# The first layer's root product moved from the first edge stage to the second, with the features copied by ScalarE and the message products one group behind

**Profiler page.** The page is one execution under the profiler, slowest core; times in us unless marked ns, Lnnn a source line. Parts: engine busy times, 40 slices in busy tenths (PEclk is TensorE's granted clock), DMA queues, the critical chain, the costliest instruction groups (busy, mean ns, idle before and its releaser), DMA issues. The chain is left out here.

```text
span 1545.5 us, 28584 instructions
## 1 busy us (share of the span) xinstructions
PE 1235.7 (80%) x6480; PEld 856.4 (55%) x6480; DVE 1060.2 (69%) x3345; ACT 486.0 (31%) x1080; POOL 1142.9 (74%) x1188
## 2 busy tenths in 40 slices
PE   4788888799888576666666677669999999999996
PEld 2455555466556355545543333337777777777775
DVE  4788888888777499999985555435555555555555
ACT  1222222122222011011010101015666666666666
POOL 6777777777777577777777777757777777777774
PEclk9899999999999799999995555559999999999998
DMA  8777777778886666666654454434555555555553
GB/s 164 197 201 200 201 207 205 200 221 250 231 229 195 186 167 153 160 156 153 158 128 127 121 133 121 102 102 129 157 157 156 155 159 154 155 154 153 161 152 91
DMA packets 286237, 255.13 MB, mean 165 GB/s; under 512 B 175903, under 2 KB 230072, under 8 KB 286196
## 3 DMA queue, kind: packets, MB, share of 16 engines
q0 software_dynamic: 43840, 76.88, 22.2%
q1 hardware_dynamic: 146028, 74.99, 19.8%
q10 hardware_dynamic: 96328, 102.81, 19.2%
HBM read 151.62 MB, written 102.70 MB: 165 GB/s over the span
## 5 line engine op out<-in xcount | busy, mean ns | idle before, releaser
L653 POOL DMA_INDIRECT item_b<-maxima,index_b x392 | 383.8, 979 | 129.2 <-issue 107.9
L809 POOL DMA_INDIRECT item_n<-maxima,node_index x392 | 377.6, 963 | 130.8 <-issue 115.5
L360 POOL DMA_INDIRECT item<-in_x,index x392 | 379.7, 969 | 123.4 <-issue 117.4
L848 PEld LDWEIGHTS pre<-root,c 97*128 97x128 f32 (+1 forms) x784 | 197.1, 323 | 14.9 <-issue 0.8
L745 ACT ACTIVATE rows_b<-rows_tb 128x384 f32<-128x384 f32 x98 | 48.0, 490 | 466.8 <-PE rows_tb L683 466.8
L210 DVE TENSOR_TENSOR_SCAN scan_b<-bars,scan_b,messages_b 96x512 f32<-96x512 f32 (+2 forms) x97 | 123.0, 1268 | 89.6 <-PE messages_b L675 89.6
L848 PE MATMUL pre<-root,c 97*128 97x96 f32 (+1 forms) x784 | 183.4, 377 | 0.0
L667 PE MATMUL item_tb<-ident,item_b 128*96 128x128 f32 x392 | 81.3, 344 | 118.0 <-DMA item_b<-maxima,index_b 118.0
L667 PEld LDWEIGHTS item_tb<-ident,item_b 128*96 128x96 f32 x392 | 49.2, 153 | 227.2 <-DMA item_b<-maxima,index_b 201.5
L675 PE MATMUL messages_b<-feat_b,w 128*96 128x512 f32 x196 | 138.8, 798 | 37.0 <-DVE feat_b L718 37.0
L200 DVE SCALAR_TENSOR_TENSOR unused<-iota,src_col,picked 128x196 f32<-128x196 int16 x392 | 140.5, 414 | 37.0 <-PE picked L192 33.7
(11 more groups left out here) (97 smaller groups left out, 2151.2 us busy)
## 6 DMA issues: line engine op xcount, KB each, us to landing
maxima<-rows ACTq DMA_DIRECT2D x97, 384.0 KB
feat_b<-src_side SPq DMA_DIRECT2D x97, 256.0 KB, 3.1
src_side<-side ACTq DMA_DIRECT2D x97, 192.0 KB
maxima<-rows_b ACTq DMA_DIRECT2D x97, 192.0 KB
xs<-in_x SPq DMA_DIRECT2D x97, 192.0 KB, 2.5
out<-result ACTq DMA_DIRECT2D x97, 192.0 KB
src_row<-src_rows SPq DMA_DIRECT2D x98, 128.0 KB, 3.8
bars<-barred SPq DMA_DIRECT2D x97, 96.0 KB
```

Of the source, the lines that this page charges most:

```text
L360: p.indirect_dma_start(item[g.slot][0:g.parts, u, 0:D], None, x[:, :], bass.IndirectOffsetOnAxis(ap=index[g.slot][0:g.parts, u:u + 1], axi ...
L653: nc.gpsimd.indirect_dma_start(item[g.slot][0:g.parts, u, :], None, maxima_halves[:, :], bass.IndirectOffsetOnAxis(ap=index[g.slot][0:g.pa ...
L809: nc.gpsimd.indirect_dma_start(item[g.slot][0:g.parts, u, :], None, maxima[:, :], bass.IndirectOffsetOnAxis(ap=node_index[g.slot][0:g.part ...
L848: last = nc.tensor.matmul(pre2[g.pair][0:g.parts, u, :], c1[g.pair][:, u:g.width:U], root2[:, :], start=False, stop=(u == U - 1))
```

**Old kernel.**

| what | value |
|---|---|
| median of 3 runs | 1545.39 us (1541.61 to 1553.01) |
| span of the profiled execution | 1545.5 us |
| busy PE / DVE / ACT / POOL | 1235.7 / 1060.2 / 486.0 / 1142.9 us |
| POOL gather, mean of one: first, second, third stage | 969 / 979 / 963 ns, 392 of each |
| POOL waiting for a buffer that TensorE frees: first, second, third stage | 1.5 / 0.9 / 3.7 us |
| first-stage message product (L388, 512 columns), mean of one instruction | 611 ns |
| running maximum (L210), mean in the first and second stage | 1263 and 1268 ns |
| last gather of a stage, start: first, second | 504.70 / 1017.43 us |
| first gather of the next stage, start | 515.71 / 1030.42 us |

**Computes.**

```python
# N = 50000 nodes, E = 50000 edges, sorted by dst; 96 features, 32 edge attributes
def _egnn_conv(x, src, dst, edge_attr, W_msg, W_edge, W_root, b):
    msg = x[src] @ W_msg + edge_attr @ W_edge
    agg = jax.ops.segment_max(msg, dst, num_segments=x.shape[0])
    agg = jnp.where(jnp.isneginf(agg), 0.0, agg)
    return agg + x @ W_root + b

c1 = leaky_relu(_egnn_conv(X, src, dst, edge_attr, W1_msg, W1_edge, W1_root, b1))
c2 = leaky_relu(_egnn_conv(c1, src, dst, edge_attr, W2_msg, W2_edge, W2_root, b2))
out = _layernorm(X + c2, axis=-1, eps=1e-05)
```

**Change tried.** In the first stage the root product, its bias and its PSUM bank go. `feat` gets four buffers, is filled by ScalarE in place of VectorE, and is stored whole, in one DMA, as the side array (the raw source features and attributes). In the second stage TensorE starts an accumulation with the root product of the loaded features and adds the gathered maxima to it by transposes into the same bank; ScalarE adds the bias, VectorE applies the leaky ReLU. Messages have two banks in both stages, and in the second stage the product runs one group behind the arrival and the way back two groups behind.

```diff
@@ -67,6 +67,7 @@
         self.start = self.index * GROUP
         self.round = i + j // SLOTS
         self.pair_round = i * (SLOTS // 2) + j // 2
+        self.quad_round = i * (SLOTS // 4) + j // 4
 
     def back(self, n):
 
@@ -216,24 +217,21 @@
                 WIDE = D + DE
                 index = [sb(f"index{n}", [P, U], i32) for n in range(SLOTS)]
                 item = [sb(f"item{n}", [P, U, WIDE]) for n in range(SLOTS)]
-                feat = [sb(f"feat{n}", [P, GROUP]) for n in range(2)]
+                feat = [sb(f"feat{n}", [P, GROUP]) for n in range(4)]
                 scan = [sb(f"scan{n}", [D, GROUP]) for n in range(2)]
-                side = [sb(f"side{n}", [D, GROUP]) for n in range(2)]
                 rows = [sb(f"rows{n}", [P, U, 2 * D]) for n in range(2)]
                 item_t = [ps(f"item_t{n}", [P, GROUP]) for n in range(2)]
-                messages = ps("messages", [D, GROUP])
-                roots = ps("roots", [D, GROUP])
+                messages = [ps(f"messages{n}", [D, GROUP]) for n in range(2)]
                 rows_t = ps("rows_t", [P, U, D])
                 index_loaded = [sem(f"index_loaded{n}") for n in range(SLOTS)]
                 attr_loaded = [sem(f"attr_loaded{n}") for n in range(SLOTS)]
                 bars_loaded = [sem(f"bars_loaded{n}") for n in range(SLOTS)]
                 gathered = [sem(f"gathered{n}") for n in range(SLOTS)]
                 transposed, feat_ready = sem("transposed"), sem("feat_ready")
-                messages_ready, roots_ready = sem("messages_ready"), sem("roots_ready")
-                scanned, side_ready = sem("scanned"), sem("side_ready")
+                messages_ready, scanned = sem("messages_ready"), sem("scanned")
                 rows_back, rows_ready = sem("rows_back"), sem("rows_ready")
                 rows_stored = [sem(f"rows_stored{n}") for n in range(2)]
-                side_stored = [sem(f"side_stored{n}") for n in range(2)]
+                feat_stored = [sem(f"feat_stored{n}") for n in range(4)]
                 pool_step, halves_cleared = sem("pool_step"), sem("halves_cleared")
 
 
@@ -335,7 +333,8 @@
                     sp.wait_ge(zero_stored, 16)
                     for n in range(2):
                         sp.wait_ge(rows_stored[n], 16 * (GROUPS // 2))
-                        sp.wait_ge(side_stored[n], 32 * (GROUPS // 2))
+                    for n in range(4):
+                        sp.wait_ge(feat_stored[n], 16 * len(range(n, GROUPS, 4)))
 
                 @block.gpsimd
                 def _(pool):
@@ -383,14 +382,10 @@
 
                     def products(g):
                         pe.wait_ge(feat_ready, g.index + 1)
-                        if g.back(1):
-                            pe.wait_ge(scanned, g.index)
-                        nc.tensor.matmul(messages[:, 0:g.width], w1[:, :], feat[g.pair][:, 0:g.width],
+                        if g.back(2):
+                            pe.wait_ge(scanned, g.index - 1)
+                        nc.tensor.matmul(messages[g.pair][:, 0:g.width], w1[:, :], feat[g.quad][:, 0:g.width],
                                          start=True, stop=True).then_inc(messages_ready, 1)
-                        if g.back(1):
-                            pe.wait_ge(side_ready, g.index)
-                        nc.tensor.matmul(roots[:, 0:g.width], root1[:, :], feat[g.pair][0:D, 0:g.width],
-                                         start=True, stop=True).then_inc(roots_ready, 1)
 
                     def go_back(g):
 
@@ -490,11 +485,6 @@
                                             ALU.is_equal).then_inc(hot_ready, 1)
 
                     def body(g):
-                        dve.wait_ge(transposed, g.index + 1)
-                        if g.back(2):
-                            dve.wait_ge(roots_ready, g.index - 1)
-                            dve.wait_ge(side_stored[g.pair], g.pair_round * 32)
-                        v.tensor_copy(feat[g.pair][:, 0:g.width], item_t[g.pair][:, 0:g.width]).then_inc(feat_ready, 1)
                         if not g.late and g.back(HFIRST):
                             one_hots(g.back(HFIRST))
                         if g.late:
@@ -508,7 +498,7 @@
                             dve.wait_ge(scanned, g.index)
                         if g.back(2):
                             dve.wait_ge(rows_back, g.index - 1)
-                        running_maximum(g, scan, messages).then_inc(scanned, 1)
+                        running_maximum(g, scan, messages[g.pair]).then_inc(scanned, 1)
 
                     def finish_counts():
 
@@ -566,12 +556,13 @@
                                   src_code[0:16, 0:(GROUPS * GROUP - EDGES) // 16]).then_inc(code_stored, 16)
                     act.wait_ge(weights_loaded, 16 * 8)
 
-                    def sides(g):
-                        act.wait_ge(roots_ready, g.index + 1)
-                        if g.back(2):
-                            act.wait_ge(side_stored[g.pair], g.pair_round * 32)
-                        s.activation(side[g.pair][:, 0:g.width], roots[:, 0:g.width], ACT.Identity,
-                                     bias=bias1[:, :]).then_inc(side_ready, 1)
+                    def features(g):
+                        act.wait_ge(transposed, g.index + 1)
+                        if g.back(4):
+                            act.wait_ge(messages_ready, g.index - 3)
+                            act.wait_ge(feat_stored[g.quad], g.quad_round * 16)
+                        s.activation(feat[g.quad][:, 0:g.width], item_t[g.pair][:, 0:g.width], ACT.Copy)\
+                            .then_inc(feat_ready, 1)
 
                     def row_copy(g):
                         act.wait_ge(rows_back, g.index + 1)
@@ -585,21 +576,19 @@
                         act.dma_start(group_rows(maxima, g), rows[g.pair][0:g.parts, :, :])\
                             .then_inc(rows_stored[g.pair], 16)
 
-                    def store_side(g):
-                        act.dma_start(side_of(g, D, P), feat[g.pair][D:P, 0:g.width])\
-                            .then_inc(side_stored[g.pair], 16)
-                        act.wait_ge(side_ready, g.index + 1)
-                        act.dma_start(side_of(g, 0, D), side[g.pair][:, 0:g.width])\
-                            .then_inc(side_stored[g.pair], 16)
+                    def store_features(g):
+                        act.wait_ge(feat_ready, g.index + 1)
+                        act.dma_start(side_of(g, 0, P), feat[g.quad][:, 0:g.width])\
+                            .then_inc(feat_stored[g.quad], 16)
 
                     def body(g):
+                        features(g)
                         if g.back(1):
                             row_copy(g.back(1))
                             if g.static and g.index == 1:
                                 act.wait_ge(halves_cleared, 2)
                             store_rows(g.back(1))
-                        sides(g)
-                        store_side(g)
+                        store_features(g)
 
                     each_group(act, body)
                     row_copy(Group(0, GROUPS - 1))
@@ -613,13 +602,14 @@
                 feat = [sb(f"feat_b{n}", [P, GROUP]) for n in range(SLOTS)]
                 scan = [sb(f"scan_b{n}", [D, GROUP]) for n in range(2)]
                 rows = [sb(f"rows_b{n}", [P, U, D]) for n in range(2)]
-                item_t = [ps(f"item_tb{n}", [D, GROUP]) for n in range(2)]
-                messages = ps("messages_b", [D, GROUP])
+                biased = [sb(f"biased_b{n}", [D, GROUP]) for n in range(2)]
+                pre = [ps(f"pre_b{n}", [D, GROUP]) for n in range(2)]
+                messages = [ps(f"messages_b{n}", [D, GROUP]) for n in range(2)]
                 rows_t = ps("rows_tb", [P, U, D])
                 index_ready = sem("index_ready")
                 side_loaded = [sem(f"side_loaded{n}") for n in range(SLOTS)]
                 gathered = [sem(f"gathered_b{n}") for n in range(SLOTS)]
-                transposed, summed, feat_ready = sem("transposed_b"), sem("summed"), sem("feat_ready_b")
+                transposed, biased_ready, feat_ready = sem("transposed_b"), sem("biased_ready_b"), sem("feat_ready_b")
                 messages_ready, scanned = sem("messages_ready_b"), sem("scanned_b")
                 rows_back, rows_ready = sem("rows_back_b"), sem("rows_ready_b")
                 rows_stored = [sem(f"rows_stored_b{n}") for n in range(2)]
@@ -660,19 +650,23 @@
                 @block.tensor
                 def _(pe):
                     def arrive(g):
+                        pe.wait_ge(side_loaded[g.slot], (g.round + 1) * 16)
+                        if g.back(2):
+                            pe.wait_ge(biased_ready, g.index - 1)
+                        nc.tensor.matmul(pre[g.pair][:, 0:g.width], root1[:, :], feat[g.slot][0:D, 0:g.width],
+                                         start=True, stop=False)
                         pe.wait_ge(gathered[g.slot], (g.round + 1) * 64)
```

(54 more changed lines are left out.)

**Outcome.** Slower: a run takes 1.3% more time than it did.

The changed kernel takes 1569.0 us (median of 4 runs, 1560.64 to 1573.64) against 1544.38 us before (4 runs, 1541.61 to 1553.01): a ratio of 1.0129, 95% interval 1.0088 to 1.0169. The forecast of 1546 us, range 1531 to 1564, missed it by 23 us.

A forecast was written before the change was run, and what follows sets the result against it. The prediction took GpSimd's gathers to bound all three stages, with none of the 1176 gathers touched. First-stage changes counted nothing and the second stage's end added 1 to 2 us to 1545, giving 1546 us, range 1531 to 1564.

The forecast's parts named there:

- the gathers bound all three stages: All stages: POOL busy 1142.9 us plus issue waits of 117.4, 115.5 and 107.9 us make 1483.7 of 1545.5 us.
- the first stage's changes lie beside the gathers and are worth nothing: First stage: less TensorE and VectorE work and a copy moved to ScalarE, all beside the gathers, change the time by nothing.
- a lighter VectorE, if it touched the gathers at all, would shorten them: Gathers: the only possible gain, shorter gathers from VectorE's lighter load; faster by over 1% given chance 0.11.
- TensorE keeps its clock in the second stage and takes the root product in its stride: Second stage, later window: two 798 ns products need 5.2 us against a 5.13 us pace; busier TensorE should keep the higher clock.
- the loss that was feared there: Second stage, later window: low clock, TensorE about 6.0 us against 5.13, some 45 us lost; slower by over 1%: 0.15.
- the 1.3 us of one more running maximum at the stage's end: End of second stage: the product a group behind puts one more running maximum, about 1.3 us, ahead of the last.

**Why the prediction was wrong.**

**Main cause.** GpSimd's gathers bound the kernel, and a gather is not free of VectorE: while VectorE builds the one-hots for counting edges per node (matrices of zeros and ones; nine instructions on end, about 2.6 us per group), a gather of 0.94 us can be held for as long as 3.16 us. The change altered when these runs begin, and the first stage's 392 gathers went from a mean of 969 to 1030 ns, 23.9 us in all, which is nearly the whole difference (1569.0 us against 1544.38; forecast 1546). With the one-hots left out but for the first two of 50 batches, the changed kernel took 1539.39 us and the kernel before 1538.28 us, both with gathers of 956 ns.

**That the gathers bound all three stages: right.** It is why 61 ns on one instruction show in full. GpSimd's waits did not move: 118.3 us of issue in the first stage, 117.4 before.

**That the first stage's changes lie beside the gathers and are worth nothing: this is the step that failed.** The prediction looked only for waits of GpSimd on other engines, and there are next to none (0.6 us for a buffer in the whole of the changed first stage, 1.5 us before); the cost sits inside the gather's own duration. The mean of 969 ns already held the sign of it, since gathers in the same trace that overlap no one-hots take 0.95 us, and the long ones lie where VectorE builds one-hots. The prediction took the mean for the cost of the instruction and did not ask what made up the rest.

**That a lighter VectorE, if it touched the gathers at all, would shorten them: wrong in direction.** VectorE's busy time between 60 and 310 us fell from 218.34 to 168.25 us and the gathers became longer. What matters is not how busy VectorE is but where its runs of one-hots fall in the gathers' beat. In the traces of the six kernels that build them, between 60 and 310 us, only 4 of 133 gathers that began 0.1 to 0.6 us ahead of a run took over 1.15 us, but 68 of 113 that began between 0.1 us before and 0.7 us after its start. Before, the feature copy stood ahead of each run, so a run began as soon as a group's gathers had been transposed and copied, and groups came evenly (running maxima 5.03 us apart, standard deviation 0.34 us): 32 of 47 runs began 0.1 to 0.6 us into a gather. In the changed kernel it was 17 of 44. The copy had gone to ScalarE, without its root product TensorE's granted clock fell from 0.98 to 0.85 in that stretch, and groups came 3.6 to 10.1 us apart. Putting back only a root product's worth of TensorE work gave 1560.95 us and only the copy 1562.92 us, each against 1547.09 before; both together gave 1550.39 us against 1549.27 before (1.0019, 0.9994 to 1.0044), with 29 of 47 runs at the old place. So the time comes back when both parts do; that the beat is the link between them and the collisions fits all of these runs but was not isolated: no run moved the one-hots alone to a chosen point of a gather. What makes the groups uneven is open too. The collisions do not, since without the one-hots the changed kernel's groups still came 3.1 to 9.3 us apart.

**That TensorE keeps its clock in the second stage and takes the root product in its stride: right.** The added product costs 645 ns an instruction, inside the 611 to 798 reckoned with; the clock in the later window rose from 0.71 to 0.89, and the stage's gathers took 501.5 us in place of 501.7. So the loss that was feared there, put at some 45 us at a low clock (0.87 us a group for 56 groups is nearer 49), did not come, and the 1.3 us of one more running maximum at the stage's end did not show either (12.9 us to the next stage's first gather, 13.0 before).

**What was ruled out.** Stores that bunch were the plausible rival, since groups went through in pairs and a whole feature store follows the row store after half a microsecond. Issuing the feature store first gave 1563.58 us (1547.09 before), and in the changed kernel without one-hots the stores bunched at least as much (the DMA engines over 95% busy in 28% of the microseconds from 100 to 300 us, 22% with them), while the gathers between 60 and 310 us had a mean of 947 ns and one of 199 took over 1.15 us.

The Trainium skill names a mechanism that would do this: its page "SBUF — State Buffer", section "SBUF: two separate sides", says that GpSimd writes the descriptors of its DMAs through ports that it shares with VectorE, and that while VectorE runs in a two-port fast mode such a DMA waits, though its transfer is not slowed. The trace agrees that the gather instruction grows, and between 60 and 310 us no gather outside the one-hot runs took over 1.15 us; that the one-hots run in such a mode no run here shows. That section gives the end of the VectorE instruction plus about 115 ns as the moment of release. The trace agrees in part: in the changed kernel 14 of the 32 gathers over 1.15 us between 60 and 310 us ended 0.12 us after the last instruction of a run (one of 2.33 us at 243.70 us, the run at 243.58); the others ended inside a run or later, one of 3.16 us 1.1 us after its run (241.06 against 239.95 us).

Open: which instruction of the run holds the gather, and why most gathers that overlap one are not held; where the run begins in a gather explains a part. Before, 133 of 194 gathers between 60 and 310 us overlapped a run and their mean was 995 ns; after, 107 of 179 did, with 1192 ns.

**What to carry to other kernels.**

Where gathers of GpSimd set the pace, read the spread of their durations as well as the waits: a mean above the shortest common value can mean that another engine reaches into them, and the overlap of the long ones with other engines' instructions points to which. Work that is taken off engines that are not the bottleneck can still cost time, because it moves the moment at which something else runs. Before blaming bunched transfers, take away the suspected instruction in both kernels: if they come out level, as here with 1539.39 and 1538.28 us, the difference hangs on it.

**What the runs showed of the hardware that was not expected.**

- A gather of 128 rows takes GpSimd 0.94 us undisturbed and up to 3.16 us beside VectorE's one-hots (bf16 results, nine instructions without a gap). It stayed held across several short VectorE instructions, not just one: in the changed kernel 14 of 32 long gathers ended 0.12 us after the last of a run.
- The gather instruction does not care how full the DMA engines are in these runs: with the one-hots left out and the engines over 95% busy in 28% of the microseconds from 100 to 300 us, its mean between 60 and 310 us was still 947 ns.
- TensorE with less work got slower products: with the root product gone the counting products (392 columns) rose from 333 to 400 ns, at a granted clock of 0.85 in place of 0.98 (60 to 310 us). Each of the 18 stretches at half speed (1.2 GHz) came behind an idle stretch of TensorE of 2.2 to 5.2 us.
